# One exponential per head instead of one per pair of heads, in the two attentions of a fused layer

### Which function is being tuned?

```
qh, kh, vh = split_heads(sh @ wq.T), split_heads(enc @ wk.T), split_heads(enc @ wv.T)
scores = jnp.einsum('bhqd,bhkd->bhqk', qh, kh) / math.sqrt(hd)      # first attention, 8 heads of 16
standard_out = jnp.einsum('bhqk,bhkd->bhqd', jax.nn.softmax(scores, axis=-1), vh)
...
dots = jnp.einsum('bhqd,bhkd->bhqk', q, k) * SCALE                   # second attention, 8 heads of 16
out = jnp.einsum('bhqk,bhkd->bhqd', jax.nn.softmax(dots, axis=-1), v)
```

### What does the change do?

Each of the two attentions now takes four exponentials of 128x512 in a step in place of two of 128x1024. Each score product tells ScalarE of its own end, each score product waits for the exponential of its own head one step before, and each value product waits for the exponential of its own head.

```diff
@@ def scores(a, n, pr)
                 if n >= 1:
-                    pe.wait_ge(exp_done[a], 2 * (n - 1) + pr + 1)
+                    pe.wait_ge(exp_done[a], GH * (n - 1) + 2 * pr + 1)
...
                 for j in range(2):
                     h = 2 * pr + j
-                    mm = pe.matmul(ps[:, SC + h, :], ks[:, slot_of(a, g), h, t * P:(t + 1) * P],
-                                   qs[:, slot_of(a, g), h, cols(q)], start=True, stop=True)
-                mm.then_inc(scores_ready[a], 1)
+                    if j == 1 and n >= 1:
+                        pe.wait_ge(exp_done[a], GH * (n - 1) + h + 1)
+                    pe.matmul(ps[:, SC + h, :], ks[:, slot_of(a, g), h, t * P:(t + 1) * P],
+                              qs[:, slot_of(a, g), h, cols(q)], start=True, stop=True).then_inc(scores_ready[a], 1)
@@ def weigh_values(a, n)
                 g, t = n // STEPS, n % NT
-                pe.wait_ge(exp_done[a], 2 * n + 2)
...
                 for j in range(GH):
+                    pe.wait_ge(exp_done[a], GH * n + j + 1)
                     c = VW * (2 * j + g)
                     mm = pe.matmul(ps[32 * j:32 * j + 32, OB, :], va[a][:, t, c:c + 2 * HD], prob[:, n % 3, j, :],
                                    start=(t == 0), stop=(t == NT - 1))
@@ the second attention of two heads, its first two steps
-                            pe.wait_ge(exp_done[0], 4 * STEPS)
+                            pe.wait_ge(exp_done[0], 2 * STEPS * GH)
@@ def exps(a, n)
-                for pr in range(2):
-                    act.wait_ge(scores_ready[a], 2 * n + pr + 1)
-                    act.activation(prob[:, n % 3, 2 * pr:2 * pr + 2, :], ps[:, SC + 2 * pr:SC + 2 * pr + 2, :], ACT.Exp,
+                for h in range(GH):
+                    act.wait_ge(scores_ready[a], GH * n + h + 1)
+                    act.activation(prob[:, n % 3, h, :], ps[:, SC + h, :], ACT.Exp,
                                    scale=HD ** -0.5).then_inc(exp_done[a], 1)
```

### What does the profiler show before the change?

How to read it: one execution, slowest core, us unless ns; L and a number is a source line. 1 busy time by engine, 2 the same in 40 slices (tenths; PEclk the granted TensorE clock), 3 DMA queues, 4 the chain that set the end, 5 groups by cost and what they waited for, 6 DMA issues and landing times. The chain is left out here.

```text
span 3334.8 us, 43735 instructions
## 1 busy us (share of the span) xinstructions
PE 2882.7 (86%) x15510; PEld 1211.6 (36%) x15510; DVE 2229.2 (67%) x4251; ACT 1727.6 (52%) x2592; POOL 639.9 (19%) x558
## 2 busy tenths in 40 slices
PE   4889898998889898998989898898989988898945
PEld 1224432263224532263223632254322622344324
DVE  4664876668774786658775687658765687747840
ACT  1355465555555464555555565554555565554613
POOL 3010230104120230103220140102310050102322
PEclk9699898998999898998989899998989999998967
DMA  4004530163103630154201730144301631035324
GB/s 105 1 21 140 113 64 5 49 186 73 27 14 100 159 65 2 52 166 84 37 14 54 193 65 13 41 131 101 64 9 45 186 73 27 14 122 137 64 73 141
DMA packets 171571, 252.50 MB, mean 76 GB/s; under 512 B 26323, under 2 KB 80287, under 8 KB 171215
## 3 DMA queue, kind: packets, MB, share of 16 engines
q1 hardware_dynamic: 162127, 230.65, 27.3%
q0 software_dynamic: 9216, 18.89, 2.2%
HBM read 192.59 MB, written 56.86 MB: 75 GB/s over the span
## 5 line engine op out<-in xcount | busy, mean ns | idle before, releaser
L1336 DVE TENSOR_REDUCE blockmax<-ps 128x1 f32<-128x512 f32 x1728 | 1135.5, 684 | 397.8 <-PE ps L705 389.2
L1150 ACT ACTIVATE prob<-ps 128x1024 f32<-128x1024 f32 x1024 | 996.2, 1021 | 527.9 <-PE ps L880 518.5
L705 PE MATMUL ps<-ks,qs 96*128 96x512 bf16 x1728 | 688.6, 414 | 200.1 <-DVE blockmax L1336 127.7
L880 PE MATMUL ps<-qs,ks 99*128 99x512 bf16 x2048 | 631.7, 400 | 5.4 <-ACT prob L1150 4.5
L705 PEld LDWEIGHTS ps<-ks,qs 96*128 96x128 bf16 x1728 | 165.4, 102 | 860.2 <-DVE blockmax L1336 655.6
L1195 ACT ACTIVATE prob<-ps,b1t 128x128 f32<-128x128 f32 x828 | 236.7, 369 | 205.4 <-PE ps L983 203.2
L896 PE MATMUL ps<-prob,va_b 128*32 128x512 f32 x2048 | 287.0, 634 | 5.3 <-ACT prob L1150 5.3
L880 PEld LDWEIGHTS ps<-qs,ks 99*128 99x128 bf16 x2048 | 197.5, 102 | 247.2 <-issue 65.5
L896 PE MATMUL ps<-prob,va_a 128*32 128x512 f32 x2048 | 286.5, 633 | 0.0
L589 POOL TENSOR_TENSOR rs<-vn,vec 128x1 f32<-128x1 f32 (+1 forms) x43 | 42.9, 997 | 1253.7 <-DVE vn L1281 884.7
L1347 DVE TENSOR_REDUCE blockmax<-ps 128x2 f32<-128x1024 f32 x192 | 225.4, 1221 | 45.9 <-PE ps L743 44.9
(11 more groups left out here) (229 smaller groups left out, 3344.6 us busy)
## 6 DMA issues: line engine op xcount, KB each, us to landing
shared<-in_w SPq DMA_DIRECT2D x108, 256.0 KB, 3.1
prob<-in_w SPq DMA_DIRECT2D x108, 256.0 KB, 3.3
parts_dram<-parts SPq DMA_DIRECT2D x34, 768.0 KB, 4.8
ks<-parts_dram SPq DMA_DIRECT2D x204, 128.0 KB, 4.2
qs<-parts_dram SPq DMA_DIRECT2D x204, 128.0 KB, 6.3
routed<-in_w SPq DMA_DIRECT2D x90, 256.0 KB, 3.4
xe<-in_w SPq DMA_DIRECT2D x54, 256.0 KB, 3.1
oatt<-in_w SPq DMA_DIRECT2D x54, 256.0 KB, 3.1
```

The source lines that it names most:

```text
L705: pe.matmul(ps[:, MX + n % 2, :], qs[0:ROWS, slot, h, tile * P:(tile + 1) * P], ks[0:ROWS, slot, h, cols(k)], start=True, stop=True).then_ ...
L880: mm = pe.matmul(ps[:, SC + h, :], ks[:, slot_of(a, g), h, t * P:(t + 1) * P], qs[:, slot_of(a, g), h, cols(q)], start=True, stop=True)
L1150: act.activation(prob[:, n % 3, 2 * pr:2 * pr + 2, :], ps[:, SC + 2 * pr:SC + 2 * pr + 2, :], ACT.Exp, scale=HD ** -0.5).then_inc(exp_done ...
L1336: dve.tensor_reduce(blockmax[:, unit_of(j), cell_of(j), k:k + 1], ps[:, MX + n % 2, :], AX.X, ALU.max).then_inc(blocks_used[f], 1)
```

### How long did it take before?

| | |
|---|---|
| median of 3 runs | 3337.78 us |
| the profiled execution's own time | 3336.73 us |
| its span in the profile | 3334.8 us |
| TensorE matmuls busy | 2882.7 us (86%) |
| VectorE busy | 2229.2 us (67%) |
| ScalarE busy | 1727.6 us (52%) |
| exponentials of the change (L1150), 1024 of 128x1024 | 996.2 us, mean 1021 ns |
| maximum reductions (L1336), 1728 | 1135.5 us, mean 684 ns |
| scores (L880), 2048 | 631.7 us, mean 400 ns; idle before 5.4 us, 4.5 of it for L1150 |
| values (L896), 2048 and 2048 | 287.0 and 286.5 us; idle before 5.3 and 0.0 us |
| mean granted TensorE clock | 0.933 |

### What did the forecast say?

TensorE itself and VectorE's maximum blocks were taken to hold back full steps, leaving ScalarE over 1.1 us of slack; its longer work and earlier start cancel, summing to zero within 5 us: 3339 us, range 3320 to 3370.

### What happened to the run time?

New time over old: 0.9979, so close to no change.

The changed kernel takes 3332.27 us (median of 20 runs, 3324.74 to 3336.1), the kernel before 3337.91 us beside it. The ratio is 0.9979, with a 95% interval of 0.997 to 0.9989: 5.6 us faster. The profiled execution took 3334.68 us.

What follows compares the result with a forecast made beforehand.

Steps and rivals of the forecast that it cites:

- the sum: Whole kernel: ScalarE's added work and earlier start cancel, and finer waits release nothing; zero, within 5 us.
- the faster side: Whole kernel: faster by over 0.2%, given a chance of 0.24.
- The full steps: Attention steps: exponentials take 2.10 us in place of 1.94, may start 0.21 us sooner; over 1.1 us of slack.
- The finer waits: Values in both attentions: they wait for exponentials the scores ahead already waited for, so finer waits release nothing.
- The strongest way to slower: Waits between the four value products stagger them: 0.03 us for each of three in 512 steps, 46 us; slower 0.32.
- The way to faster: TensorE's weight loads idle 49.5 us for an exponential ahead of the scores; a part could go; faster 0.24.
- The tight places: Steps with one or no maximum block: earlier start helps, longer ScalarE hurts; 5 us at most either way.

### Why was the prediction wrong?

**What was forecast and what came.** The forecast was no change: 3339 us, from 3320 to 3370, with a sum of zero within 5 us. Measured were 3332.27 us against 3337.91 beside it, a ratio of 0.9979 (0.997 to 0.9989). The time is inside the range, but the kernel moved to the faster side, to which a chance of 0.24 was given. That the time lies inside the range says little for the sum: the range is 50 us wide, the change moved the time by 5.6 us, and the sum held nothing that moved it.

**The full steps: right.** The prediction let four exponentials of 128x512 take 2.10 us in place of 1.94, begin 0.21 us sooner, and leave the step alone. The trace shows 2.06 us, 0.21 us sooner, and the same 3.10 us from step to step. In these steps TensorE and the reductions of the maximum blocks set the pace (657.7 us of waits for them, 655.6 before), and ScalarE's extra time costs nothing. The Trainium skill, "ScalarE: Activation LUTs", section "What ACT_TABLE_LOAD costs", puts an operation without pointer operands at 186 ns + 0.833 ns for each column, and says that neighbours overlap by about 93 ns. By it one of 512 columns would take an estimated 613 ns; the trace has 604, and a median distance of 478 ns between them, which is an overlap of 126 ns and longer than the page's.

**The finer waits: right that they bring nothing, and the rival fell.** The strongest way to slower was that waits between the four value products stagger them, for 46 us. With the finer waits alone, on exponentials in pairs and in ScalarE's old code, the kernel took 3337.26 us, 0.9993 of the kernel before (0.9984 to 1.0002). With the finer exponentials and one wait for all four values it took 3334.19 us, as fast as the changed kernel within the intervals. The way to faster that was named, the 49.5 us that weight loads wait for an exponential ahead of the scores, did not move either (49.5 us after).

**The tight places: this step failed.** The prediction had the earlier start and the longer ScalarE cancel in steps with one or no maximum block, 5 us at most either way, and put the sum at zero. They don't cancel: the exponentials start 0.21 us sooner and take 0.12 us longer, so the last one ends 0.09 us sooner. (The prediction's own figures, 0.21 and 0.16, left 0.05 us, which it counted as nothing.) Where ScalarE is what TensorE waits for, scores and exponentials follow each other in a ring, and the ring is shorter by that much. The tight step of the first attention, from values to values, went from 2.27 to 2.18 us, the last five steps of the first attention lost 0.11 us together, and two steps of the token attention some 0.10 us each.

The prediction also held that the values wait for nothing that the scores ahead of them have not waited for. That is wrong at the end of the token attention, where nothing stands between the last exponentials and the last values. There TensorE stood still for 0.66 us in each pass, which are the 5.3 us of idle time ahead of the values on the page before. That is gone, and the next pass begins 5.36 to 5.46 us after the first of the last four scores, not 5.50 to 5.56.

These places are the main cause of the measured outcome: together some 0.5 us in each of the eight passes, 4 us of the 5.6. TensorE's idle matmul time ahead of scores and values fell from 10.7 us to 1.3, and the distances between products that lie wholly at full clock in both traces sum to 3.9 us less. The places follow the single heads through every variant that was run. The tight step takes 2.18 us in all four kernels that have single heads there and 2.26 to 2.29 in all five that have pairs, at each of seven passes and whatever the clock did elsewhere. With single heads only in the last step of the token attention and the first two of the first attention, the next pass began 5.36 to 5.44 us after the last scores; with single heads in all steps but these, 5.49 to 5.54. Over whole runs it shows at equal clock: in the runs whose mean granted clock was 0.932 or 0.933, the kernel before took 3339.4 us (mean of 14) and the changed one 3331.9 (mean of 8). What these 7.5 us hold beyond the 4 us lies in stretches at half clock or was not traced to a place.

**The clock was not in the sum, and it weighs as much as the gain.** TensorE ran at 2.4 or 1.2 GHz, and the prediction has no term for a change in the stretches at 1.2. In the changed kernel the clock fell 1.4 to 1.5 us after the first product of a pass in all seven changes of passes; before the change it did so in one. The granted clock over the second of them is 0.74, and was 1.00. In the profiled runs the stretches at half clock took 1.9 us of the 3.9 back. What makes it fall just there is not settled, but neither the single heads nor a late ScalarE do it alone. With both, in the changed kernel and with one wait for all four values, the clock fell within 2 us of the first product in seven and six of the seven changes. With a late ScalarE and pairs it fell in one of seven, in each of two kernels. With single heads in all steps and a ScalarE that starts on time it fell in one of seven, and with single heads in all steps but three in none. With pairs and a ScalarE on time it fell in three of seven in one kernel and in none in another. The mean clock can also differ between runs of one program: that last variant ran five times at 0.939 or 0.940, in 3306 to 3313 us, and three times at 0.929, in 3331 to 3334 us. The Trainium skill, "TensorE: Matmul & The Clock Gate", section "What's actually happening", says that the same kernel can meet the gate at another moment from run to run; the two mean clocks of those eight runs agree with it.

**A late start of ScalarE, and what the change is worth without it.** The row of idle time "4.86 <-issue" ahead of ScalarE's first operation of a pass was in the trace, and the prediction left it out. In the kernel before and in the changed one ScalarE starts the pass 2 us after TensorE, and the exponentials of the first two steps pile up behind it. Both were run again with 69 semaphore instructions that nobody waits for added to ScalarE's loop body, and with the same work. With them ScalarE started on time in both, the kernel before took 3324.83 us in place of 3338, and the changed one 3309.01 in place of 3332. Between these two the change is worth 15.8 us, not 5.6, but most of the difference between 15.8 and 5.6 is the clock, whose median was 0.936 in the one and 0.940 in the other. At equal clock (0.937 and 0.938, two runs of each) they are 9.4 us apart, against 7.5 us in the runs at equal clock without the 69 instructions. In distances wholly at full clock it is 5.2 us against 3.9.

### What carries over to other kernels?

An engine that is half idle can still set the time in a few places: look for the steps with the least other work and for the end of each loop, where nothing stands between its last operation and the one that waits for it, and count what a finer grain gives there. It is worth little per place, and it is paid by the engine's fixed cost in all the others, so it pays only where that engine has room. Before a change of some tenths of a per cent is explained by what it does, compare it with a variant that has the same work and another length of code, compare runs of equal mean clock, and look at each engine's first operation behind the loop's branch.

### What did the runs show of the hardware that was not expected?

- **The length of ScalarE's loop body decides whether it starts the next pass on time.** ScalarE's first operation came 0.1 to 0.2 us ahead of TensorE's first product with 485, 486, 543 and 613 instructions in its loop body, and 1.9 to 2.6 us behind it with 416 and 544, at all seven changes of passes of every trace. The number of instructions alone was changed from 416 to 485 and from 544 to 613, and the late start went both times. 416 and 544 lie 128 instructions apart. The instruction queue (q14) moved 95 to 97 packets of 8 KB with 416, 485, 486 and 543 instructions, and 103 with 544 and 613, so one instruction more than 543 brings one packet more for each pass. So it looks as if the start is late when the loop ends just behind the start of such a packet. That is argued from these lengths and counts; the fetch itself was not shown.
- **Instructions that do nothing made the kernel faster**: 69 semaphore updates more for each image took the kernel before from 3338.43 to 3324.83 us (ratio 0.9956, 0.9943 to 0.997).
- **The same program runs at two mean clocks**, 0.929 and 0.94, with 23 us between them; whether something else differed in its slower runs is open, as none of them was traced. Products, exponentials and reductions of equal count, with a loop body of 485 instructions and a ScalarE on time in both, took 3324.83 us at a clock of 0.936 with coarse waits and 3314.59 us at 0.939 with fine ones. In distances wholly at full clock the two traces are 0.7 us apart, so nearly all of the difference lies in stretches with the clock down. It fell within 2 us of the first product in three of seven changes of passes with the coarse waits and in none with the fine ones; whether the waits had a part in that is not settled.
